# Last tile of a two-layer adapter kernel: the roundings of its adapters moved to another place and shared between VectorE and GpSimd

## What was changed

It touches the last tile (31) alone. ScalarE makes this tile's two high halves before `lwT_high` of tile 30 instead of behind it. GpSimd makes the low half of the first sample only. The low half of the second sample is made by VectorE, in the iteration that has layer 1 alone, behind `x1T_low` of tile 31 and ahead of its `sum_low`; VectorE loads the number of the adapter itself. The counts that TensorE waits for stay as they were.

```diff
-            def iteration(q, r, l0=True, l1=True, ahead=True, ahead2=True, loaded=None):
+            def iteration(q, r, l0=True, l1=True, ahead=True, ahead2=True, loaded=None, last_l0=False):
...
                 if l1:
                     score_exps(q, r - 1)
+                if last_l0:
+                    adapter_high(q, r, adapters)
                 if l1:
                     lwT_high(q, r - 1)
-                if l0:
+                if l0 and not last_l0:
                     adapter_high(q, r, adapters)
...
-            iteration(0, TILES - 1, ahead=False, ahead2=False)
+            iteration(0, TILES - 1, ahead=False, ahead2=False, last_l0=True)
...
+            def last_adapter_low():
+
+                e = dve.value_load(ids[0:1, 2 * SAMPLES - 1:2 * SAMPLES], min_val=0, max_val=EXPERTS - 1)
+                dve.wait_ge(adapter_hi_done, 2 * TILES)
+                dve.tensor_tensor(adapter[:, :, 1, 1, :],
+                                  folded[:, bass.ds(e, 1), :, :].rearrange("p a k n -> p (a k) n"),
+                                  adapter[:, :, 1, 0, :], ALU.subtract).then_inc(adapter_lo_done, 1)
...
                 if l1:
                     x1T_low(q, r - 1)
+                if l1 and not l0:
+                    last_adapter_low()
                 if l0:
                     routing(q, r)
...
-            def adapter_low(q, r):
+            def adapter_low(q, r, last=False):
...
-                for b in range(2):
+                for b in range(1 if last else 2):
...
-                adapter_low(q, r)
+                adapter_low(q, r, last=not ahead)
```

## The computation

```python
# layer 0
y  = einsum('bct,bcd->bdt', x, weights0[cond0])            # 64x64 mixing matrix chosen by sample
h0 = y @ W_base.T + b_base
route = normalized top-2 of softmax(y @ W_gate.T)           # over 8 experts
x1 = x + h0 + einsum('bner,eor->bno', (y @ A.T) * route, B) # rank 16
# layer 1
z   = einsum('bsi,boi->bso', x1, weight1[adapter_ids])      # 1024x1024 matrix chosen by sample
s   = 8 * softmax(z @ Wr.T + br)
out = x1 + 2 * einsum('bshr,hor,bsh->bso', z @ A1.T, B1, s)
```

## Where the time went without the edit

| | |
|---|---|
| time, median of 3 runs | 766.86 us (766.81 to 767.2) |
| the profiled execution's own time | 765.97 us |
| its span | 763.8 us |
| TensorE (PE) busy | 737.2 us, 97% of the span |
| VectorE (DVE) busy | 396.9 us, 52% |
| ScalarE (ACT) busy | 202.9 us, 27% |
| GpSimd (POOL) busy | 251.0 us, 33% |
| share of PE in the chain that ended last | 96% |
| PE busy in the last of 40 equal slices | 3 tenths |
| granted clock, mean of the span | 0.989 |

### One profiled run, no edit

How to read it: one execution, slowest core, us unless ns; L and a number is a source line. 1 busy time by engine, 2 the same in 40 slices (tenths; PEclk the granted TensorE clock), 3 DMA queues, 4 the chain that set the end, 5 groups by cost and what they waited for, 6 DMA issues and landing times.

```text
span 763.8 us, 14260 instructions
## 1 busy us (share of the span) xinstructions
PE 737.2 (97%) x4768; PEld 719.1 (94%) x4768; DVE 396.9 (52%) x1198; ACT 202.9 (27%) x490; POOL 251.0 (33%) x150
## 2 busy tenths in 40 slices
PE   2999999999999999999999999999999999999993
PEld 2999999999999999999999999999999999999992
DVE  2442035665556555555556665555555555566653
ACT  1111123332222232222323322222322223233220
POOL 1111043333333333333333333333333333333332
PEclk9999999999999999999999999999999999999995
DMA  9999400101111111111101111111111111011001
GB/s 330 358 397 361 151 1 30 55 32 53 56 55 55 55 55 55 55 55 55 55 31 51 35 47 55 55 55 55 55 55 55 55 55 55 34 49 44 13 28 55
DMA packets 16677, 62.16 MB, mean 81 GB/s; under 512 B 2068, under 2 KB 2068, under 8 KB 16660
## 3 DMA queue, kind: packets, MB, share of 16 engines
q1 hardware_dynamic: 15122, 55.09, 19.5%
q0 software_dynamic: 1232, 6.33, 2.3%
q10 hardware_dynamic: 306, 0.53, 0.3%
HBM read 45.16 MB, written 16.78 MB: 81 GB/s over the span
## 4 chain that ended last, share of the span: by engine, by line
PE 96%; DMA 1%; POOLq 1%; ACT 0%; DVE 0%; ACTq 0%; issue 0%; POOL 0%; DVEq 0%
PE main_ps L273 20%; PE main_ps L274 20%; PE main_ps L275 20%; PE main_ps L391 10%; PE turn_ps L286 8%; PE low_ps L332 4%; PE turn_ps L332 4%; PE turn_ps L320 4%; PE out_ps L273 2%; PE out_ps L274 2%; PE out_ps L275 2%; DMA ids<-in_cond_ids 1%; POOLq L52 1%; PE low_ps L375 1%; PE out_ps L369 0%
## 5 line engine op out<-in xcount | busy, mean ns | idle before, releaser
L273 PE MATMUL main_ps<-w_lo,yT 128*128 128x386 f32 (+1 forms) x768 | 271.3, 353 | 0.0
L274 PE MATMUL main_ps<-w_hi,yT 128*128 128x386 f32 (+1 forms) x768 | 260.4, 339 | 0.0
L275 PE MATMUL main_ps<-w_hi,yT 128*128 128x386 f32 (+1 forms) x768 | 260.2, 339 | 0.0
L768 POOL TENSOR_TENSOR adapter<-folded,adapter 128x1088 fp32r<-128x1088 f32 x64 | 160.5, 2529 | 18.6 <-issue 18.6
L273 PEld LDWEIGHTS main_ps<-w_lo,yT 128*128 128x128 f32 x768 | 145.2, 189 | 0.1
L274 PEld LDWEIGHTS main_ps<-w_hi,yT 128*128 128x128 f32 x768 | 145.2, 189 | 0.0
L275 PEld LDWEIGHTS main_ps<-w_hi,yT 128*128 128x128 f32 x768 | 144.5, 188 | 0.0
L764 POOL TENSOR_TENSOR wait_col<-zero_cols 128x1 f32<-128x1 f32 x32 | 6.2, 193 | 367.9 <-ACT adapter L444 367.9
L585 DVE COPY hg<-main_ps 128x136 f32<-128x136 f32 x32 | 9.6, 299 | 168.7 <-PE main_ps L275 168.7
L757 POOL TENSOR_TENSOR ring<-ring,bias_rows 128x1024 f32<-128x1024 f32 x32 | 76.3, 2384 | 52.3 <-PE turn_ps L286 46.0
L434 ACT CAST yT<-turn_ps 128x512 fp32r<-128x512 f32 x64 | 37.5, 586 | 190.8 <-PE turn_ps L286 188.6
(11 more groups left out here) (93 smaller groups left out, 775.3 us busy)
## 6 DMA issues: line engine op xcount, KB each, us to landing
stage<-in_w SPq DMA_DIRECT2D x40, 512.0 KB, 6.4
ring<-in_x SPq DMA_DIRECT2D x32, 512.0 KB, 3.3
out<-ring SPq DMA_DIRECT2D x32, 512.0 KB, 2.6
y<-in_w POOLq DMA_DIRECT2D x5, 464.0 KB, 6.3
bias_rows<-in_w POOLq DMA_DIRECT2D x5, 464.0 KB, 6.5
ag_raw<-in_ag SPq DMA_DIRECT2D x1, 544.0 KB, 5.0
cond_table<-in_w_cond ACTq DMA_DIRECT2D x2, 256.0 KB
y<-in_b POOLq DMA_DIRECT2D x1, 512.0 KB, 6.7
```

The source lines that it names most:

```text
L273: pe.matmul(dst, st_hi, mv_lo, start=start, stop=False, skip_group_check=True)
L274: pe.matmul(dst, st_lo, mv_hi, start=False, stop=False, skip_group_check=True)
L275: return pe.matmul(dst, st_hi, mv_hi, start=False, stop=stop, skip_group_check=True)
L768: pool.tensor_tensor(adapter[:, :, b, 1, :], folded[:, bass.ds(e, 1), :, :].rearrange("p a k n -> p (a k) n"), adapter[:, :, b, 0, :], ALU ...
```

## Expected

TensorE bounds nearly the whole span, but in the last 20 us it waits 4.44 us for GpSimd. An earlier start of 1.4 us plus 0.2 us by the clock sum to 1.6 us: 765.3 us, range 763.0 to 766.2.

## On the chip

Change in run time: -0.21%.

| | before | after |
|---|---|---|
| time, median (lowest to highest) of 14 runs each | 766.84 us (766.22 to 767.89) | 765.51 us (764.02 to 765.8) |
| ratio to before | | 0.9979, 95% interval 0.9971 to 0.9988 |
| span of the profiled execution | 763.8 us | 763.6 us |
| granted clock, mean of the span | 0.989 | 0.993 |

A forecast was written before the change was run, and what follows sets the result against it.

The forecast's parts named there:

- the earlier start of the products: Tile 31's tail: the low products on TensorE start at 747.3 us instead of 748.69, 1.4 us earlier.
- the clock: TensorE's low products in the tail: the first 0.2 us or so run at 2.4 GHz, worth about 0.2 us.
- GpSimd's pair bound the end: Last 20 us: GpSimd's second low half, ending at 748.58 us, releases TensorE, so its 4.92 us are on the path.
- VectorE would end last in its place: Tile 31's tail: VectorE takes over the end, its new subtraction running from near 745.9 to 747.2 us.
- the estimate of 1.30: VectorE's new subtraction of 1088 columns: 1.30 us, estimated from 1.225 us for the same operation on 1024 columns.
- the load of the adapter's number would hide: VectorE, tile 31: the number's load hides behind the last subtraction, so the new one starts near 745.9 us.
- its way to no gain: The load does not hide, VectorE and late rounding lose about 1.5 us, time stays 766.9; within 0.2% had chance 0.42.
- the late rounding: The rounding behind ScalarE's moved copies: in the no-gain case it and VectorE lose about 1.5 us.
- the likeliest case: TensorE's clock still falls near 747.56 us; about 0.2 us gained on the first products, the rest costing what it did.
- some 2 us if the clock stayed up through all the products: Low products in the tail: shorter idle time keeps the clock up, some 2 us more; 8 products take 2.15 us.
- ScalarE's earlier copies bind nothing: ScalarE's two copies (2.11 us) start near 738.7 instead of 740.75, end near 740.8; GpSimd, done near 744.1, binds nothing.
- The rounding that they now precede: The rounding behind ScalarE's copies, started at 740.59 us before, slips by about 0.2 us and should stay in slack.

## Afterwards

### Why the prediction was right, and which of its steps missed

The prediction was faster by 1.6 us, 765.3 us; measured were 1.33 us and 765.51 us. The time and the direction held. Two of its terms missed, in opposite directions: the earlier start of the products was put at 1.4 us and measured 0.73, the clock at 0.2 us and measured 0.77. That their sum came out at 1.5 us in the traces, so near to 1.6, is luck: the misses of 0.7 and 0.6 us cancel.

- **The main cause.** After its last turn of rows TensorE idled in the kernel before until GpSimd had made two low halves of the adapters one after the other, 4.92 us. In the changed kernel it waits until VectorE has made one, behind the low parts of the turned rows. Counted from the turn, the products start 4.74 us after it instead of 5.47: 0.73 us. The other part of the gain is TensorE's clock: it fell from 2.4 to 1.2 GHz 0.9 us behind the start of the products, not 1.1 us ahead of it, and they took 3.23 us instead of 4.00. With both the tail, from the turn to the last addition, is 1.51 us shorter in the two traces; the medians differ by 1.33 us.
- **That GpSimd's pair bound the end: right.** In the kernel before TensorE idled 4.44 us until the pair was done, and with ScalarE's copies moved ahead and nothing else changed, the same pair started 2.2 us earlier against the turn, the products 2.1 us earlier, and the kernel took 763.25 us beside 766.54 us for the kernel before on the same chip.
- **That VectorE would end last in its place: right.** In the changed kernel GpSimd ends at 745.34 us and VectorE at 749.18. Its subtraction of 1088 columns took 1.29 us, against the estimate of 1.30 from one of 1024 columns.
- **That the load of the adapter's number would hide: wrong.** The prediction had the products start 1.4 us earlier; it was 0.73. VectorE stood for 0.75 us between the last low part and its new subtraction. With the load placed one iteration ahead, where VectorE idled for 2.4 us, the gap was gone, the products started 0.85 us earlier still and the kernel took 763.93 us, 2.6 us less than the kernel before on the same chip. The prediction gave no reason for its "should hide". On GpSimd such a load does hide: its two subtractions follow each other without a gap although one stands between them, but there the first one takes 2.5 us, and VectorE's last one before the load takes 0.69. The prediction named this as its way to no gain, priced with the late rounding at 1.5 us; the load cost half of that, and the rounding nothing.
- **The clock: the mechanism right, the term mis-sized.** 0.2 us was predicted for the likeliest case, from the fall at 747.56 us in the kernel before, taken as if it stayed there, with products that start just ahead of it; the trace after has 0.77 us, the fall being 4.6 us behind the end of the last turn of rows and not 3.3. The prediction had allowed for some 2 us if the clock stayed up through all the products; it did so through the first 0.9 us of them. That a fall was there to be won back is shown by filling the idle time with extra products: the 16 products then took 2.2 us, and the kernel before took 765.47 us with them, 1.4 us less than without. When the clock falls does not follow from the idle time alone: with VectorE's share alone TensorE idled 3.70 us, as in the changed kernel (3.71 us), and there the clock fell 0.13 us ahead of the products, which took 3.76 us instead of 3.23.
- **That ScalarE's earlier copies bind nothing: right, and they also give nothing beside VectorE's share.** The rounding that they now precede was to slip by 0.2 us and did not slip: it started 0.30 us behind the start of TensorE's transpose, against 0.31 us before. The kernel with the copies in their old place took 765.34 us, the same as the changed one (765.51) within the spread of the runs. The prediction did not see that the two halves of the change are substitutes and not a sum: both shorten the same wait. Its own numbers had it: GpSimd done with one half near 744.1 us would have been done with the second 2.46 us later, near 746.6, ahead of the 747.2 us that it gave VectorE. VectorE's share, placed behind the low parts of the turned rows, begins only after them; with GpSimd's pair begun early instead, the products started 1.4 us sooner (3.35 us behind the turn against 4.74). No run places VectorE's share ahead of those low parts.

The Trainium skill, in "TensorE: Matmul & The Clock Gate", Part 1, says that the monitor behind the clock gate runs free of the kernel, so that the point of a transition varies from run to run. The traces fit that, though they are of five kernels, one execution each, and not of runs of one: the fall came 3.3, 3.6, 3.7, 4.3 and 4.6 us behind the end of TensorE's last turn.

### What to carry to other kernels

When two edits shorten the same wait, time each alone: here an earlier start of the slow engine's pair was worth 3.29 us, and sharing it out to the fast engine, behind work that ended later, took about 2 us of that back. A load of a register in front of an instruction on the path is better placed where its engine idles: here it did not hide behind an instruction of 0.69 us, and on GpSimd it hid behind one of 2.5 us. Time that is saved on TensorE's wait in a tail can bring about as much again through the clock (0.77 us beside 0.73 here), but do not count on that part: between two kernels with the same idle time it differed by half a microsecond.

### What the runs showed of the hardware that was not expected

- The load of one number on VectorE left a gap of 0.75 us in front of the operation that needs it, when it stood behind a 0.69 us operation; placed early it left none.
- The clock falls at an instant that does not follow the idle time alone: with 3.70 and 3.71 us of idle time it fell 0.13 us ahead of the products and 0.9 us behind their start. With 2.31 us of idle time (ScalarE's copies moved ahead and nothing else changed) it still fell, at 748.52 us, 1.4 us after TensorE had started again.
- Filling 4.4 us of idle time with products that nobody reads made the kernel before 1.36 us faster (766.83 to 765.47 us): the clock stayed at 1.00 through the 16 products behind them.
